# Lining up the loads of a slot: keys after x, first rows after own rows, context after keys

### What does this kernel compute?

```python
def xattn(q, k, v):                    # q = layernorm(x), k = v = ctx, 8 heads of 64
    gi = concatenate([q, k, v], axis=-1)
    ig = gi @ igate_w.T + igate_b
    fg = gi @ fgate_w.T + fgate_b
    cs = cumsum(log_sigmoid(fg))
    log_D = tril(cs[:, None] - cs[None, :]) + ig[None, :]
    m = max(log_D, axis=-1)
    D = exp(log_D - m)
    C = (qh @ kh.T) / sqrt(64) * D
    n = maximum(abs(C.sum(-1)), exp(-m))
    h = (C / (n + 1e-6)) @ vh
    return layernorm_per_head(h) * out_w

x = x + xattn(layernorm(x), ctx, ctx)  # x, ctx: 128 batches of 256 x 512, f32
x = x + ffn(layernorm(x))              # 512 x 512, inputs and weights rounded to fp8
```

### What was edited?

SP waits at three more places of a slot: for x of the slot to have landed before it issues keys, for the own rows to have landed before the first context rows, and for the keys to have landed before the context. Where a slot has no such load, the wait is left out.

```diff
+            def x_landed(b):
+                if live(b) and b.k >= EARLY + 4:
+                    sp.wait_ge(x_in[b.k % X_RING], b.count(16, 16, X_RING))
+
+            def own_landed(b):
+                if live(b):
+                    sp.wait_ge(own_in[b.k % OWN_RING], b.count(16, 16, OWN_RING))
+
+            def keys_landed(b):
+                if live(b) and b.k >= RING:
+                    sp.wait_ge(keys_in[b.k % RING], b.count(16, 16, RING))
+
             def slot(m):
                 if live(m + 10):
                     load_x(m + 10)
...
                 if live(m - 1):
                     load_own(m - 1)
+                x_landed(m + 10)
                 if live(m + 7):
                     load_keys(m + 7)
+                own_landed(m - 1)
                 if live(m) and live(m + 1) and m.k > 0:
                     load_first(m + 1)
+                keys_landed(m + 7)
                 if live(m) and live(m + 3):
                     load_c(m + 3)
```

### Where does the old version spend its time?

One profiled execution on the slowest core, in us unless ns is written; L12 is line 12 of the kernel. 1 busy time (PEld: TensorE's weight loads), 2 busy tenths in 40 slices (PEclk: granted clock), 3 DMA queues, 4 the chain that ended last, 5 costly groups with the idle time before them and its releaser, 6 DMA issues.

```text
span 275.4 us, 10141 instructions; the slowest of 8 cores (267.4 to 275.4 us)
## 1 busy us (share of the span) xinstructions
PE 216.4 (79%) x3955; PEld 144.1 (52%) x3970; DVE 216.1 (78%) x542; ACT 169.2 (61%) x400; POOL 190.0 (69%) x170
## 2 busy tenths in 40 slices
PE   0279255599859899799788999998899999976483
PEld 0255033257536667476556677565565766743131
DVE  2659588665867899968985989798989999999932
ACT  1594674547754978758875887755764755743340
POOL 1896089788557758665786497689779779769400
PEclk9999869689997999979997999999999999999959
DMA  6989988974574486985496575645476454412024
GB/s 147 313 250 366 267 293 225 244 254 148 149 224 131 103 277 199 318 221 164 146 302 192 162 240 195 197 164 149 154 245 193 130 185 126 157 79 76 0 80 159
DMA packets 19179, 52.48 MB, mean 191 GB/s; under 512 B 3832, under 2 KB 6008, under 8 KB 19128
## 3 DMA queue, kind: packets, MB, share of 16 engines
q1 hardware_dynamic: 18608, 51.50, 60.0%
q10 hardware_dynamic: 520, 0.28, 0.4%
HBM read 41.72 MB, written 10.06 MB: 188 GB/s over the span
## 4 chain that ended last, share of the span: by engine, by line
PE 50%; DVE 18%; issue 12%; ACT 11%; DMA 5%; SPq 1%; POOL 1%; DVEq 0%; ACTq 0%; POOLq 0%
PE work L703 10%; PE y L751 6%; PE qk L669 6%; PE turn L602 4%; PE turn L587 4%; DMA x_sb<-in_x 3%; ACT zq L1005 2%; PE arg L649 2%; PE y L749 2%; PE work L682 2%; PE work L716 2%; DVE bn L1195 2%; DMA arg_queries<-query_parts 2%; PE y L730 2%; DVE o_sb L1319 2%
## 5 line engine op out<-in xcount | busy, mean ns | idle before, releaser
L396 POOL TENSOR_TENSOR x<-x,h_r 128x512 f32<-128x512 f32 x30 | 32.4, 1079 | 21.2 <-DVE x L1269 16.3
L403 POOL TENSOR_TENSOR x<-x,w_out 128x512 f32<-128x512 f32 x30 | 41.8, 1394 | 2.5 <-POOL x L396 0.5
L703 PE MATMUL work<-c_first,dec 128*64 128x65 f32 x512 | 37.0, 226 | 5.3 <-DVE dec L1219 3.6
L703 PEld LDWEIGHTS work<-c_first,dec 128*64 128x64 f32 x512 | 33.1, 140 | 14.2 <-issue 10.3
L858 ACT ACTIVATE dec<-arg 128x384 f32<-128x384 f32 x64 | 30.5, 477 | 12.1 <-PE arg L652 12.0
L703 PE MATMUL work<-c_sb,dec 128*64 128x65 f32 x512 | 37.2, 227 | 0.0
L408 POOL TENSOR_TENSOR x<-x,o_sb 128x512 f32<-128x512 f32 x29 | 36.8, 1285 | 0.0
L669 PE MATMUL qk<-qT,kT 64*64 64x128 f32 (+1 forms) x1024 | 31.1, 259 | 7.1 <-issue 3.8
L669 PEld LDWEIGHTS qk<-qT,kT 64*64 64x64 f32 x1024 | 26.2, 139 | 13.9 <-issue 11.2
L1219 DVE TENSOR_TENSOR dec<-qk,dec 128x768 f32<-128x768 f32 x32 | 30.3, 946 | 3.8 <-PE qk L669 3.7
L703 PEld LDWEIGHTS work<-c_sb,dec 128*64 128x64 f32 x512 | 33.1, 140 | 0.2 <-issue 0.2
(11 more groups left out here) (168 smaller groups left out, 550.8 us busy)
## 6 DMA issues: line engine op xcount, KB each, us to landing
c_sb<-in_ctx SPq DMA_DIRECT2D x16, 520.0 KB, 5.8
x_sb<-in_x SPq DMA_DIRECT2D x16, 512.0 KB, 7.0
kT<-in_keys SPq DMA_DIRECT2D x16, 512.0 KB, 9.4
o_sb<-in_x SPq DMA_DIRECT2D x16, 512.0 KB, 4.2
out<-o_sb SPq DMA_DIRECT2D x15, 512.0 KB, 3.5
c_first<-in_ctx SPq DMA_DIRECT2D x32, 130.0 KB, 4.2
arg_queries<-query_parts SPq DMA_DIRECT2D x15, 144.0 KB
query_parts<-arg_queries SPq DMA_DIRECT2D x2, 576.0 KB
```

What stands on the lines that cost most here:

```text
L396: eng.tensor_tensor(h, h, h_r[:, t * NH:(t + 1) * NH].unsqueeze(2).broadcast_to([P, NH, DH]), ALU.mult).then_inc(h_normed[t].sem, 1)
L403: eng.tensor_tensor(h, h, w_out[:, :], ALU.mult).then_inc(h_scaled[t].sem, 1)
L703: last = mm(work_ps[rows, u, c * W:(c + 1) * W], heads_dec[:, slot * Q:(slot + 1) * Q], src, start=True, stop=True)
```

### What were the times without the change?

| what | before |
|---|---|
| median of 3 runs (lowest to highest) | 277.19 us (275.21 to 280.74) |
| the profiled execution: time, span of its slowest core | 277.1 us, 275.4 us |
| TensorE matmul busy | 216.4 us (79%) |
| VectorE busy | 216.1 us (78%) |
| ScalarE busy | 169.2 us (61%) |
| GpSimd busy | 190.0 us (69%) |
| chain that ended last | PE 50%, DVE 18%, issue 12%, ACT 11%, DMA 5% |
| SP's queue | 51.50 MB, 60.0% of the 16 DMA engines' span |

### What did the forecast say?

TensorE was taken to set the pace, with slots of 12 to 14 us. About +1 us in two or three slots, half absorbed, against up to 1 us gained, net +0.5 us, gave 277.7 us, no change, range 273.5 to 283.0.

### What happened to the run time?

The edit cost 2.7% of the run time.

The kernel with the three waits took 283.15 us (median of 4 runs, 282.43 to 285.13) beside 276.2 us of the kernel before (median of 4 runs): a ratio of 1.0267, 95% interval 1.0208 to 1.0326. (Ratios compare only runs in the chip's faster state, so they differ a little from the quotient of the medians.) Compared once more on another chip it was 281.55 beside 277.38 us, 1.0197 (1.0018 to 1.0376). The change is slower, by about 2 to 2.7% going by the two comparisons, the second with a wide interval; the prediction said no change, with 283.0 as the upper end.

The account below looks back on a forecast made before the run.

Parts of the forecast that it names:

- land about with x and add little: Wait for own rows ahead of first rows: own rows, landing in 4.2 us, land about with x and add little.
- wait less than their slack: Later slots, which no longer load x: their waits were to stay below SP's spare time; shown slot had 5.2 us.
- The slack was counted as fixed: SP's idle time ahead of the store, 5.2 us in the slot shown, was set against the added waits.
- Context behind keys: Slots that load x: context, issued at 108.73 before, waits for keys to land and goes out near 116.
- Keys with less company: Keys issued behind x: landing estimated at 5 to 6 us, against 9.4 us in company.
- some 1 us: Store some 1 us late in slots loading x; about +1 us in two or three of these slots, half absorbed.
- context at 116: Slot shown: keys out at 110.4, landing in 5 to 6 us, so context is issued near 116 instead of 108.73.
- first rows and context land in time: Loads for later products: first rows and context have a slot or more in hand; keys land before their gate product.
- the path by which a late SP hurts: SP's in-order queue: a wait postpones store, next x, then next slot's arg_queries, whose landing had 5.88 us on the chain.
- The strongest way to a slower kernel: Keys keep 9.4 us alone, x slots end about 4 us late, arg_queries slips: 286 us; slower by over 2% has chance 0.16.
- The gain that was set against the loss: The arg_queries transfer, sharing the queues with fewer others, was to give back up to 1 us.

### Why was the prediction wrong?

It said 277.7 us and no change; the kernel took 283.15 us, 2.7% more than before. The main cause: the new waits close the slot of SyncE (SP), which issues nearly all transfers in order, into a loop with the store. Own rows (x once more, loaded into the buffer that later holds the output) may only be issued once the store issued just ahead of them has landed; with a wait for a landing behind them, the next store comes after both. With all three waits kept and one more buffer for own rows, so that they need not wait for that store, the time was back at 278.2 us beside 278.2 of before (ratio 1.0021), and SP's wait for stores fell from 36.4 to 2.6 us.

Point by point:

- **The step that failed: own rows "land about with x and add little", and the slots without x "wait less than their slack".** The prediction took the own rows' landing, 4.2 us, from the median of all loads of own rows, and that was right (4.3 after). It did not ask when they can be issued. In the slot it looked at they went out 3.25 us after x (106.63 against 103.38), the last 0.8 us of it held by a store; the row of before, from the timeline of SP:

```profile
106.63 0.36 SPq L465 DMA_DIRECT2D o_sb<-in_x  x1
```

Over the whole kernel before SP waited 23.2 us in 12 such waits. After the change the wait for own rows was a wait for store and own rows in a row: 6.67 and 4.03 us in one slot, 7.33 and 4.36 in the next, against 4.8 us of slack that the slot had had. It hits the later slots most, which load neither x nor, but for the first, keys: the six gaps from the fifth to the eleventh store grew from 68.7 to 73.0 us on the mean of the cores. With the wait for own rows alone the kernel was 0.8% slower.
- **The slack was counted as fixed.** The 5 us in which SP idled ahead of a store were also what kept the store apart from the context load. With the slack used up, the store goes out 0.4 to 0.6 us behind the context in four of seven slots of the profiled core, and lands in 3.4 to 6.2 us in place of 2.8 to 3.4 (each core's median between 150 and 235 us). The sum had no term for that. Putting the store ahead of the context shortened its landing to 3.3 to 4.2 us on the four cores that were read, but lengthened that of own rows, and the kernel stayed 1.8% slower.
- **Context behind keys: the length was about right, the place was not.** Keys with less company were estimated at 5 to 6 us; on the chain of after they took 6.79 and 5.74, and in the slot with x shown above context followed keys by 5.06. But the prediction saw "some 1 us" in two or three slots, half absorbed. By the prediction's own numbers a slot came to some 2 us: context at 116 and 1.03 us for its issue put the store at 117, against 114.93. While keys are loaded, context waits for them behind own rows, which is a loop of the same kind: with the waits for x and keys alone the kernel was 1.15% slower (interval 0.25 to 2.05%), and the store gaps grew almost only ahead of the fifth store.
- **Right:** first rows and context land in time for the products that use them, and so do keys but for one wait of 1.0 and 1.8 us on two cores. Right too was the path by which a late SP hurts: the next slot's arg_queries, for which TensorE waited 7.1 us on the slowest core after the change, and 4.1 us on the mean of the cores in place of 0.5. The strongest way to a slower kernel that the prediction named went by this path too, but from keys that still take 9.4 us. In the slots read here keys landed in 6.8 us or less, and the larger delay came from the wait for store and own rows. By the prediction's own numbers keys at 9.4 us would also have made a slot late by 5 to 6 us and not by 4. That its 286 us is not far from the measured time is luck.
- **The gain that was set against the loss,** an arg_queries transfer with less company, did not show: TensorE waited longer for that transfer, which is issued right behind the store.

The Trainium skill's page "DMA: Bandwidth & Descriptors", section "Queues, rings and completion order", says that each DMA engine takes the descriptors of one queue in ring order and that a transfer's semaphore increment lands only after every earlier write of that engine. This case agrees: after the change four 512 KB stores of the profiled core issued 0.4 to 0.6 us behind a 520 KB load were seen as landed after 5.5 to 7.3 us; before it, with the load 3.8 us or more ahead, the median was 2.8 us. By that rule a wait for a landing on a single queue can be in part a wait for whatever was issued just ahead. The runs do not tell this ordering from a plain sharing of the engines.

What stays open: whether the two parts (0.8% with the wait for own rows alone, 1.15% with the other two alone) add up plainly to the measured 2.0 to 2.7% or make each other worse, since the intervals do not tell; and why a store that lands sooner, ahead of the context, gave no time back.

### What carries over to other kernels?

Before a wait is put into an in-order issuing queue, draw the loop through it: which later issue waits for an earlier transfer of the same queue, and is the new wait between the two? If so its cost is not to be compared with the slack of one slot, but the whole loop (landing, wait, landing, issue) with the slot that the kernel has: here turns of 12.49 and 13.49 us took the place of one of 11.46. One more buffer on the edge that closes the loop made the same waits free here, 55.4 us of them.

### What did the runs show of the hardware?

The landing time of a transfer depended on what had been issued just ahead of it on the queue: a 512 KB store landed in 2.8 us (median of before's profiled core, the context load 3.8 us or more ahead) and in 5.5 to 7.3 us when it was issued 0.4 to 0.6 us behind that load. With the store moved ahead of the load it landed in 3.3 to 4.2 us, and the own rows behind took 4.4 to 5.3 us instead of 3.9 to 4.2. Holding transfers back to spare each other did not raise what the core moved per time: a mean of 187 GB/s after, 191 before.
